# Tanh scored in its PSUM bank, both layer normalisations on GpSimd, all steps written out

## What was changed

Tanh is written back into its PSUM bank, and VectorE's scoring reads it there, with its products going to a scratch tile `dot`; TensorE writes that bank again only after the scoring. GpSimd computes `xn` for both normalisations itself, right after its power of -0.5. VectorE keeps statistics and means, without the small fills; the second mean moves to the next step, behind the third query remainder (`query_lo(2)`). In GpSimd's step the negated maxima and the second normalisation move to the front, one step later than before, followed by the first normalisation and the subtraction for `z2`. ScalarE's order stays. All 71 steps are written out.

```diff
-def walk(eng, step):
-    for it in range(HEAD):
-        step(it, it % 2)
-    with eng.Fori(HEAD // UNROLL, TAIL // UNROLL) as turn:
-        for m in range(UNROLL):
-            step(UNROLL * turn + m, m % 2)
-    for it in range(TAIL, LAST):
+def walk(step):
+    for it in range(LAST):
         step(it, it % 2)
...
-            def norm_scale(n, k, mv_done, vpe_done, rstd_done):
+            def normed(n, k, mv_done, vpe_done, rstd_done, xn_done):
                 pool.wait_ge(mv_done, n + 1)
                 pool.tensor_tensor(vpe[:, k, :], mv[:, k, 1:2], eps[0:P, :], ALU.add).then_inc(vpe_done, 1)
                 pool.wait_ge(vpe_done, n + 1)
                 pool.tensor_tensor(rstd[:, k, :], vpe[:, k, :], minus_half[0:P, :],
                                    ALU.pow).then_inc(rstd_done, 1)
+                pool.wait_ge(rstd_done, n + 1)
+                pool.tensor_scalar(xn[:, k, :], res[:, n, :], mv[:, k, 0:1], rstd[:, k, :],
+                                   ALU.subtract, ALU.mult).then_inc(xn_done, 1)
...
             def step(it, par):                               # GpSimd
+                if on(n5):
+                    pool.wait_ge(s["max_done"], NU * (n5 + 1))
+                    pool.tensor_tensor(neg_max[:], row_max[:, odd, :], ...
...
+                if on(n7):
+                    normed(n7, 1, s["mv2"], s["vpe2"], s["rstd2"], s["xn2"])
                 if on(n3):
-                    norm_scale(n3, 0, s["mv1"], s["vpe1"], s["rstd1"])
+                    normed(n3, 0, s["mv1"], s["vpe1"], s["rstd1"], s["xn1"])
+                if on(n7):
+                    norm_lo(n7, 1, odd, z2, s["z2_hi"], s["z2_done"])
                 if on(n2):
...
-                if on(n6):
-                    norm_scale(n6, 1, s["mv2"], s["vpe2"], s["rstd2"])
-                if on(n4):
-                    pool.wait_ge(s["max_done"], NU * (n4 + 1))
...
-                if on(n6):
-                    norm_lo(n6, 1, par, z2, s["z2_hi"], s["z2_done"])
...
                 if on(n1):                                   # ScalarE
                     act.wait_ge(s["tok_psum"], n1 + 1)
-                    if later(n1, 2):
-                        act.wait_ge(s["score_done"], n1 - 1)
-                    act.activation(th[:, odd, :], tok_bank[:, 0:2 * D], ACT.Tanh).then_inc(s["tanh_done"], 1)
+                    act.activation(tok_bank[:, 0:2 * D], tok_bank[:, 0:2 * D], ACT.Tanh).then_inc(s["tanh_done"], 1)
...
-                dve.memset(after_stats[:, k:k + 1], 0.0)     # VectorE: statistics
+                if later(n, 1):
+                    dve.wait_ge(xn_done, n)
                 dve.bn_stats(stats[:, k, :], res[:, n, :]).then_inc(stats_done, 1)
...
-                dve.wait_ge(stats_done, n + 1)
-                dve.memset(after_stats[:, 2 + k:3 + k], 0.0)
                 dve.bn_aggr(mv[:, k, :], stats[:, k, :]).then_inc(mv_done, 1)
-            def normed(n, k, rstd_done, xn_done, split_done):
-                dve.wait_ge(rstd_done, n + 1)
-                if later(n, 1):
-                    dve.wait_ge(split_done, n)
-                dve.tensor_scalar(xn[:, k, :], res[:, n, :], mv[:, k, 0:1], rstd[:, k, :],
-                                  ALU.subtract, ALU.mult).then_inc(xn_done, 1)
...
-                        out=th[:, side, cols], in0=th[:, side, cols], in1=v_tok_s[:], scale=1.0,
+                        out=dot[:, c, :], in0=tok_bank[:, cols], in1=v_tok_s[:], scale=1.0,
...
+                if on(n7):
+                    dve.wait_ge(s["stats2"], n7 + 1)
                 maxima(2, n5, odd)
                 query_lo(2, n5, odd)
+                if on(n7):
+                    norm_mean(n7, 1, s["mv2"])
...
-                if on(n7):
-                    normed(n7, 1, s["rstd2"], s["xn2"], s["z2_done"])
...
                     dve.wait_ge(s["win_exp"], n2 + 1)
+                    if on(n3):
+                        dve.wait_ge(s["stats1"], n3 + 1)
                     dve.tensor_reduce(win_z[:], win_e[:], AX.X, ALU.add).then_inc(s["win_z_done"], 1)
                 if on(n3):
-                    norm_mean(n3, 0, s["stats1"], s["mv1"])
+                    norm_mean(n3, 0, s["mv1"])
...
-                if on(n3):
-                    normed(n3, 0, s["rstd1"], s["xn1"], s["z1_done"])
                 maxima(0, n4, par)
                 score_token(0, n1, odd)
...
-                    norm_stats(n6, 1, s["stats2"])
-                if on(n6):
-                    norm_mean(n6, 1, s["stats2"], s["mv2"])
+                    norm_stats(n6, 1, s["xn2"], s["stats2"])
...
                         if later(n, 1):                      # TensorE, token layer
-                            pe.wait_ge(s["tanh_done"], n)
+                            pe.wait_ge(s["score_done"], n)
```

More of the change, by code:

```diff
@@ L60 @@
 KT = D // 2
-HEAD, TAIL = 12, B
-UNROLL = 4
 HEADS_MADE, ATTN_SPLIT, HEADS_SPLIT = 0, 2, 3
@@ L163, in audio_tower @@
         xT = sb("xT", [128, 2, 2, 2 * 128])
-        th = sb("th", [128, 2, 2 * D])
+        dot = sb("dot", [128, 2, D])
         score = sb("score", [128, 2, PL])
@@ L177, in audio_tower @@
         mv = sb("mv", [P, 2, 2])
-        after_stats = sb("after_stats", [P, 4])
         rstd = sb("rstd", [P, 2, 1])
@@ L309, in step @@
                     sp.dma_start(w2_raw, w2).then_inc(s["w2_params"], 16)
-            walk(sp, step)
+            walk(step)
             with sp.Fori(0, NG) as g:
@@ L350, in step @@
                 odd = 1 - par
+                if on(n5):
+                    pool.wait_ge(s["max_done"], NU * (n5 + 1))
+                    pool.tensor_tensor(neg_max[:], row_max[:, odd, :], unshift[0:P, :].to_broadcast([P, NH]),
+                                       ALU.mult).then_inc(s["neg_done"], 1)
+                    pool.wait_ge(s["neg_done"], n5 + 1)
+                    if later(n5, 2):
+                        pool.wait_ge(s["maxT_psum"], n5 - 1)
+                    pool.tensor_tensor(max_hl[:, odd, 0:NH], neg_max[:], zero[0:P, :].to_broadcast([P, NH]),
+                                       ALU.add).then_inc(s["max_hi"], 1)
+                    pool.wait_ge(s["max_hi"], n5 + 1)
+                    pool.tensor_tensor(max_hl[:, odd, NH:2 * NH], neg_max[:], max_hl[:, odd, 0:NH],
+                                       ALU.subtract).then_inc(s["max_hl_done"], 1)
+                if on(n7):
+                    normed(n7, 1, s["mv2"], s["vpe2"], s["rstd2"], s["xn2"])
                 if on(n3):
-                    norm_scale(n3, 0, s["mv1"], s["vpe1"], s["rstd1"])
+                    normed(n3, 0, s["mv1"], s["vpe1"], s["rstd1"], s["xn1"])
+                if on(n7):
+                    norm_lo(n7, 1, odd, z2, s["z2_hi"], s["z2_done"])
                 if on(n2):
@@ L401, in step @@
                                               bass.bass_isa.ReduceOp.absmax).then_inc(s["amax_done"], 1)
-            walk(pool, step)
+            walk(step)
             started = 0
@@ L527, in step @@
                                        scale=inverse[:, c:c + 1]).then_inc(s["ffn_hi"], 1)
-            walk(act, step)
+            walk(step)
             act.wait_ge(s["logits_copied"], B)
@@ L647, in split_lo, with norm_stats, norm_mean @@
                                              ALU.mult, ALU.subtract).then_inc(s["ffn_lo"], 1)
-            def norm_stats(n, k, stats_done):
-                dve.memset(after_stats[:, k:k + 1], 0.0)
+            def norm_stats(n, k, xn_done, stats_done):
+                if later(n, 1):
+                    dve.wait_ge(xn_done, n)
                 dve.bn_stats(stats[:, k, :], res[:, n, :]).then_inc(stats_done, 1)
-            def norm_mean(n, k, stats_done, mv_done):
-                dve.wait_ge(stats_done, n + 1)
-                dve.memset(after_stats[:, 2 + k:3 + k], 0.0)
+            def norm_mean(n, k, mv_done):
                 dve.bn_aggr(mv[:, k, :], stats[:, k, :]).then_inc(mv_done, 1)
-            def normed(n, k, rstd_done, xn_done, split_done):
-                dve.wait_ge(rstd_done, n + 1)
-                if later(n, 1):
-                    dve.wait_ge(split_done, n)
-                dve.tensor_scalar(xn[:, k, :], res[:, n, :], mv[:, k, 0:1], rstd[:, k, :],
-                                  ALU.subtract, ALU.mult).then_inc(xn_done, 1)
             def step(it, par):
@@ L723, in step @@
                     dve.wait_ge(s["h_copied"], n3 + 1)
-                    norm_stats(n3, 0, s["stats1"])
+                    norm_stats(n3, 0, s["xn1"], s["stats1"])
+                    if not on(n2):
+                        dve.wait_ge(s["stats1"], n3 + 1)
                 if on(n2):
                     dve.wait_ge(s["win_exp"], n2 + 1)
+                    if on(n3):
+                        dve.wait_ge(s["stats1"], n3 + 1)
                     dve.tensor_reduce(win_z[:], win_e[:], AX.X, ALU.add).then_inc(s["win_z_done"], 1)
                 if on(n3):
-                    norm_mean(n3, 0, s["stats1"], s["mv1"])
+                    norm_mean(n3, 0, s["mv1"])
```

(6 more changed lines are left out.)

## What the kernel has to compute

```python
def _layernorm(x, axis=-1, eps=1e-05):
    m = jnp.mean(x, axis=axis, keepdims=True)
    v = jnp.var(x, axis=axis, keepdims=True)
    return (x - m) / jnp.sqrt(v + eps)
# token layer: windows of 4 tokens, stride 2
A = jnp.tanh(jnp.einsum('bst,dt->bsd', text_embeddings, W_w) + W_b + b)
scores = jnp.einsum('bsd,od->bso', A, V_w)[..., 0] + V_b[0]
w = jax.nn.softmax(scores[:, idx], axis=-1)
attended = jnp.einsum('bpl,bplt->bpt', w, text_embeddings[:, idx])
h = jnp.einsum('bpt,dt->bpd', attended, P_w) + P_b
# attention over a latent of rank 64, and experts
h = h + _L0_attn_ref(_layernorm(h, axis=-1), ...)
h = h + _L0_ffn_ref(_layernorm(h, axis=-1), ...)   # gate, 2 of 8 experts, one shared
```

## Baseline

| what | value |
|---|---|
| median of 3 runs | 1208.31 us (1207.73 to 1209.07) |
| profiled execution, own time | 1210.33 us |
| its span | 1208.5 us |
| busy: TensorE (PE) | 1068.9 us, 88% |
| busy: VectorE (DVE) | 958.5 us, 79% |
| busy: ScalarE (ACT) | 654.2 us, 54% |
| busy: GpSimd (POOL) | 622.6 us, 52% |

### One profiled run, no edit

One profiled execution on the slowest core, in us unless ns is written; L12 is line 12 of the kernel. 1 busy time (PEld: TensorE's weight loads), 2 busy tenths in 40 slices (PEclk: granted clock), 3 DMA queues, 4 the chain that ended last, 5 costly groups with the idle time before them and its releaser, 6 DMA issues.

```text
span 1208.5 us, 31674 instructions
## 1 busy us (share of the span) xinstructions
PE 1068.9 (88%) x9760; PEld 746.7 (62%) x9760; DVE 958.5 (79%) x2725; ACT 654.2 (54%) x1450; POOL 622.6 (52%) x1004
## 2 busy tenths in 40 slices
PE   1758899999999999999999869899999999999992
PEld 1636677777777777777777635466666666666661
DVE  5759999999999999999999829966666666666662
ACT  0247777777777777777777743344444444444440
POOL 1437776666666666676666533333333333333331
PEclk9979999999999999999999969999999999999996
DMA  6211222222112222222211000000000000000000
GB/s 216 90 40 42 61 62 59 59 59 59 59 59 59 59 60 62 58 66 61 62 63 56 16 1 0 1 3 17 17 16 13 15 17 17 16 13 15 17 17 17
DMA packets 42626, 51.35 MB, mean 42 GB/s; under 512 B 12544, under 2 KB 33760, under 8 KB 42336
## 3 DMA queue, kind: packets, MB, share of 16 engines
q1 hardware_dynamic: 42592, 50.92, 14.0%
HBM read 44.21 MB, written 6.24 MB: 42 GB/s over the span
## 4 chain that ended last, share of the span: by engine, by line
PE 70%; DVE 15%; issue 7%; ACT 3%; DMA 1%; POOL 1%; SPq 0%; DVEq 0%; ACTq 0%; POOLq 0%
PE tok_b L900 12%; PE q_bank L900 9%; PE max_b L900 8%; PE pool_b L900 8%; PE s_bank L900 8%; PE lat_b_ L900 7%; PE turn_b L900 6%; PE ctx_b L990 4%; DVE row_max L700 3%; PE ctx_b L900 3%; ACT q_a L439 2%; PE turn_b L1002 2%; DVE res L817 1%; DVE q_b L675 1%; DVE th L689 1%
## 5 line engine op out<-in xcount | busy, mean ns | idle before, releaser
L419 POOL TENSOR_TENSOR q_b<-q_b,q_a 128x508 f16<-128x508 f32 x144 | 165.7, 1151 | 301.3 <-ACT q_a L548 301.3
L548 ACT ACTIVATE q_a<-q_b 128x508 f16<-128x508 f32 x144 | 90.2, 627 | 194.4 <-DVE q_b L805 192.9
L700 DVE TENSOR_REDUCE row_max<-max_b 127x4 f32<-127x508 f32 x192 | 130.2, 678 | 9.4 <-PE max_b L900 5.1
L459 ACT ACTIVATE probs<-s_bank,exp_scale 127x508 f32<-127x508 f32 x192 | 129.7, 675 | 6.1 <-PE s_bank L900 6.1
L900 PE MATMUL max_b<-lat_a,q_a 128*127 128x127 f16 x768 | 80.9, 228 | 56.0 <-ACT q_a L439 55.3
L675 DVE TENSOR_TENSOR q_b<-q_bank,q_a 64x508 f16<-64x508 f32 x192 | 128.4, 669 | 2.3 <-ACT q_a L439 2.3
L900 PE MATMUL tok_b<-w_tok_s,xT 96*128 96x192 f32 (+1 forms) x512 | 115.5, 352 | 15.7 <-DMA xT<-in_x_t 15.7
L900 PEld LDWEIGHTS max_b<-lat_a,q_a 128*127 128x127 f16 x768 | 67.9, 139 | 88.3 <-ACT q_a L439 76.0
L664 DVE TENSOR_SCALAR xn<-res,mv,rstd 127x192 f32 (+1 forms) x128 | 103.6, 810 | 14.5 <-POOL rstd L339 14.4
L439 ACT ACTIVATE q_a<-q_bank 128x508 f16<-128x508 f32 x192 | 111.4, 580 | 4.1 <-PE q_bank L900 3.8
L900 PE MATMUL q_bank<-lat_a,head_hi 128*128 128x127 f16 x768 | 109.8, 223 | 1.2 <-DVE q_b L675 0.5
(11 more groups left out here) (178 smaller groups left out, 3062.9 us busy)
## 6 DMA issues: line engine op xcount, KB each, us to landing
wins<-in_x SPq DMA_DIRECT2D x64, 384.0 KB, 3.6
xT<-in_x_t SPq DMA_DIRECT2D x64, 192.0 KB, 3.2
out<-res SPq DMA_DIRECT2D x16, 381.0 KB
z2T<-in_w SPq DMA_DIRECT2D x2, 1728.0 KB, 9.1
score<-score SPq DMA_DIRECT2D x64, 1.0 KB
q_b<-max_hlT SPq DMA_DIRECT2D x64, 6.0 KB
z2T<-in_w SPq DMA_DIRECT2D x1, 864.0 KB, 6.1
stage<-in_head_res SPq DMA_DIRECT2D x1, 768.0 KB, 4.9
```

Source lines behind the costliest of these rows:

```text
L419: pool.tensor_tensor(inner_lo[:, half_, :], inner[:, half_, :], inner_hi[:, half_, :], ALU.subtract).then_inc(s["inner_lo_done"], 1)
L459: act.activation(probs[:, (side + u) % 2, :], s_bank[0:P, 0:UW], ACT.Exp, scale=exp_scale[0:P, :]).then_inc(s["exp_done"], 1)
L548: act.activation(inner_hi[:, half_, :], inner[:, half_, :], ACT.Copy).then_inc(s["inner_hi_done"], 1)
L700: dve.tensor_reduce(row_max[:, side, u * U:(u + 1) * U], max_bank[0:P, 0:UW].rearrange("p (h m) -> p h m", h=U), AX.X, ALU.max).then_inc(s ...
```

## Timing with the edit

The kernel now needs 20.0% more time.

The changed kernel takes 1449.45 us (median of 4, 1445.98 to 1451.82), beside 1208.02 us for the kernel before: a ratio of 1.1995, 95% interval 1.1965 to 1.2024. The prediction was slower, 1338 us in a range of 1275 to 1390. The direction held; the size did not.

What follows compares the result with a forecast made beforehand. VectorE was taken to pace the 9.8 us step; a new chain through GpSimd, ScalarE and VectorE would delay TensorE 3.0 us, less 0.8 of slack: +2.2 us in some 60 steps, +132 us, forecast 1338 us, range 1275 to 1390.

Steps and rivals of the forecast that it cites:

- The chain: In each step, a new row of waits from the second mean to TensorE's second transposes, estimated at 4.7 us.
- Net +2.2 us in each of some 60 steps, +132 us: Per pipeline step, transposes 3.0 us later less 0.8 us of slack; +132 us over the kernel.
- 3.0 us of delay per step: At TensorE's second transposes: 6.7 us after the third maxima product starts, where before it was 3.74 us.
- 0.8 us of slack: Behind TensorE's second transposes: its 0.75 us wait for a query copy and little more go, 0.8 us in all.
- The other side of the bet: GpSimd's chain hides behind TensorE's work, freed VectorE removes most TensorE idle: 60 steps at -0.5 us, 1178 us; faster 0.09.

## Looking back

### Why the prediction was wrong in size

**Main cause of the loss.** In each of some 60 pipeline steps TensorE waits about 3.5 us for GpSimd's second subtraction (219.3 us in 64 waits), and around each of these waits the granted clock drops to 0.50, the 1.2 GHz level, for about 3.4 us, most of it while TensorE works again. The subtraction stands at the end of a chain through three engines that the new order made, and GpSimd's normalisations of 1.01 us each make it longer. Most steps take 13.75 us instead of 9.8, and the kernel 1449.45 us instead of 1208.02.

**The chain: right.** The prediction said that the second mean, its normalisation, ScalarE's copy, the window exponential, its sum, the first mean and the first normalisation would stand in one row ahead of the subtraction that releases TensorE's second transposes. The profile's chain of waits in the changed kernel lists these in that order. Moving that subtraction ahead of the first normalisation, with no work removed, took the kernel from 1449 to 1352.7 us; moving the window exponential ahead of the copy instead took it to 1363.5 us.

**The step that failed: "Net +2.2 us in each of some 60 steps, +132 us".** The prediction took 3.0 us of delay per step, gave 0.8 us of slack back, and let TensorE's work behind the stall run as before. That work does not run as before. From the second transposes to the next third maxima product the changed kernel takes 6.42 us in a step of common length, and 7.84 us in one of the three where the low stretch lasts 6.8 us. With 48 products that nobody reads filling the stall, the granted clock stayed at 1.00, the same way took 5.11 us, and the kernel took 1361.8 us, within the range predicted. The term left out is thus 88 us (1449.5 - 1361.8), and it is what put the time outside the range. The Trainium skill, in "TensorE: Matmul & The Clock Gate", section "HAM oscillation — how this bites in real kernels", describes this pattern for a loop whose waits leave TensorE idle between bursts: each burst starts throttled again. The trace agrees that a low stretch of 0.50 returns with each idle of 3.5 us, but not that each burst starts with it: from 420.20 to 421.40, right behind an idle, the granted clock was 1.00, and it was 0.50 from 421.60 to 424.60.

**Terms that were off.** GpSimd's normalisation was estimated at 0.6 us, from a subtraction of the same shape, and took 1.01: twice 0.4 us on the chain. From the third maxima product to the transposes the prediction had 6.7 us; it was 7.33. Behind the transposes the prediction left about 5.3 us to the next third maxima product (6.11 less 0.8 of slack); with the clock held up it was 5.11. So with the stall filled a step took 12.4 us, where the prediction had 12.0. Over 60 steps this is some 25 us, and with the 88 us for the clock the forecast of 1338 us becomes 1451 us, against 1449 measured. (The prediction's own sum, 1208 and 132, gives 1340 us; it wrote 1338.)

**Terms counted as nothing.** Scoring from PSUM and the written-out steps were counted as nothing; on the kernel before they gain 25 us together (1183.5 us). Whether they still gain anything in the changed kernel, where VectorE no longer paces the step, is not shown: no run took them out of it. With GpSimd applying the normalisations in the old order, scoring from PSUM still gained 11 us (1321.0 to 1309.6 us).

**Which part of the change costs what.** With the two gaining parts as the base (1183.5 us), GpSimd's application in the old order took 1309.6 us, the new order with VectorE applying 1260.0 us, and both 1449.5 us. Neither part alone explains the loss, and together they cost 63 us more than their sum; why was not tried. Taking 1.9 us of work per step from VectorE could not help against them: its busy time fell to 54% of a pipeline stretch, and it then waited like the others.

**The other side of the bet.** The case for faster was that the chain hides behind TensorE's work. It doesn't hide: one batch's transposes stand between the token products in TensorE's stream, and TensorE idles 3.5 us at them with the next four token products behind. What the freed VectorE gives was nothing where it was tried: with the first normalisation alone on GpSimd and VectorE at 79%, the kernel took 1191.4 us, 8 us more than with it on VectorE.

### What to carry to other kernels

Before moving work to an engine with idle time, follow the new waits once round the step through every engine's own order: here an engine that was busy 52% of the span came to set the time, because its results were needed one after the other. A stall on TensorE is to be priced with the work behind it as well: look whether the granted clock falls around such idle stretches, over several steps and not only one, and test it by filling the stall with products that nobody reads. When several parts are changed at once, run each alone; two parts of this change were gains that the others buried.

### What the runs showed of the hardware

**A VectorE instruction can be held for the length of a GpSimd instruction.** In the kernel before, VectorE's first normalisation takes 1.26 us, and it ends 0.1 us after GpSimd's window product; the second, beside nothing of that kind, takes 0.37 us. From the timeline of the kernel before:

```profile
404.88 0.37 DVE L664 TENSOR_SCALAR xn<-res,mv,rstd 127x192 f32 x1
...
407.04 1.47 POOL L357 TENSOR_TENSOR wins<-wins,win_w 127x768 f32<-127x768 f32 x1
...
407.36 1.26 DVE L664 TENSOR_SCALAR xn<-res,mv,rstd 127x192 f32 x1
```

Where the normalisations were taken off VectorE and tanh was still scored from SBUF, the scoring product fell into that place and was stretched in turn, to 1.58 us (405.96 to 407.54, while GpSimd's product ran from 405.87 to 407.34). The Trainium skill, in "SBUF — State Buffer", section "Terms", has VectorE and GpSimd share a pair of ports that one holds for a whole instruction while the other is blocked. The trace agrees for these two instructions, which last until just after GpSimd's product.

**Scoring from PSUM is not held.** With both inputs in SBUF, as in the kernel before, the scoring product of 192 columns took 401 to 1022 ns, median 655. With only this part changed, so that one input lies in PSUM, it took 396 to 418 ns beside the same GpSimd instructions. PSUM is not quicker in itself: where GpSimd was idle, from 52.13 to 56.09 us, the kernel before took 0.40 us from SBUF too. From its timeline:

```profile
39.18 1.02 DVE L689 CUSTOM_DVE_ANT_0 th<-th,v_tok_s,vb_s 128x192 f32<-128x192 f32 x1
...
52.62 0.40 DVE L689 CUSTOM_DVE_ANT_0 th<-th,v_tok_s,vb_s 128x192 f32<-128x192 f32 x1
```

Over 128 products that is some 32 us of VectorE's time (about 250 ns each), of which 25 us came off the kernel.

**GpSimd is 2.7 times slower at this normalisation.** 1010 ns against VectorE's 370 ns when VectorE is not held. On GpSimd it takes 1.7 to 1.8 times as long as the subtraction of two tiles of the same shape (603 ns before, 548 after).

**The loop costs something.** Writing the steps out gained 10 us on the kernel before, with a step of 9.71 us in its timeline, where the kernel before had 9.87. It gave nothing more once tanh was scored in PSUM; why was not tried.
